# The last token tile in the ring buffer, another order of weight slabs, normalising two tiles ahead, and mask pieces between the statistics

## What was changed

The last tile moves from set 0 (misc) to set 1 (ring slot 2). The places of the weight pieces are given in the order misc, slot 2, slot 0, slot 1 for pieces 2, 3, 4, 5 and so on; piece 13 is put into misc, and from there on a piece takes the ring slot used longest ago. ScalarE normalises tile t + 2, not t + 1, after it has copied tile t, from tile 8 on. GpSimd starts mask pieces 10 to 15 after tiles 10, 11 and 12, and VectorE sums pieces 8 to 15 behind the statistics of tiles 10 to 13; pieces 4 to 7 are summed behind those of tiles 2, 3 and 4, and the second narrow slab is masked before tile 7's statistics, not after.

```diff
@@ -83,16 +83,20 @@
 
 
 
+
     last_misc = JA[7].pieces[1][0]
     slot_of = []
     for item in range(LAST_ITEM):
         if item < 2:
             slot_of.append(item)
-        elif item <= last_misc + 3:
-            slot_of.append([2, 0, 1, MISC_SLOT][(item - 2) % 4])
+        elif item < last_misc:
+            slot_of.append([MISC_SLOT, 2, 0, 1][(item - 2) % 4])
+        elif item == last_misc:
+            slot_of.append(MISC_SLOT)
         else:
-            slot_of.append(slot_of[item - 3])
-    assert slot_of[last_misc] == MISC_SLOT and MISC_SLOT not in slot_of[last_misc + 1:]
+
+            ages = {w: max(i for i in range(item) if slot_of[i] == w) for w in range(3)}
+            slot_of.append(min(ages, key=ages.get))
     slot_of.append(LAST_SLOT)
     out = []
     for item, where in enumerate(slot_of):
@@ -112,6 +116,9 @@
 
 
 SHARED = 4
+
+
+AHEAD = 8
 
 
 BACKLOG = {7: [0, 1, 2, 3], 9: [4, 5, 6, 7], 11: [8, 9], 13: [10, 11],
@@ -328,7 +335,7 @@
 
 
 
-    XSET = [0, 1, 2] * 4 + [0, 1, 0, 0]
+    XSET = [0, 1, 2] * 4 + [0, 1, 0, 1]
 
     def xprev(t):
 
@@ -338,7 +345,9 @@
     def xuse(t):
         return sum(XSET[e] == XSET[t] for e in range(t))
 
+    LAST_IN_MISC = max(t for t in range(NT) if XSET[t] == 0)
     LAST_IN_RING = max(t for t in range(NT) if XSET[t] == 1)
+    assert LAST_IN_MISC == 14 and LAST_IN_RING == 15
 
     def xf(t):
         return (misc[:, 0:8192], ring[:, 2 * SLOT:3 * SLOT], xT[:, 12 * D:14 * D])[XSET[t]].bitcast(F32)
@@ -494,16 +503,17 @@
                     normalised(t)
                 if t == 8:
                     mask_of(8, 2)
-                if t == LAST_IN_RING:
-                    g.wait_ge(c_xn, LAST_IN_RING + 1)
-                    g.wait_ge(c_xq, LAST_IN_RING + 1 - SHARED)
+                if 10 <= t <= 12:
+                    mask_of(2 * t - 10, 2)
+                if t == LAST_IN_MISC:
+                    g.wait_ge(c_xn, LAST_IN_MISC + 1)
+                    g.wait_ge(c_xq, LAST_IN_MISC + 1 - SHARED)
                     a_piece(JA[2], 0)
-            mask_of(10, 6)
+            g.wait_ge(c_xn, LAST_IN_RING + 1)
+            g.wait_ge(c_xq, LAST_IN_RING + 1 - SHARED)
             a_piece(JA[2], 1)
             mask_of(16, 8)
             a_piece(JA[3], 0)
-            g.wait_ge(c_xn, NT)
-            g.wait_ge(c_xq, NT - SHARED)
             made = 24
             for j in range(3, len(JA)):
                 if made < NPIECE:
@@ -745,6 +755,10 @@
                                   AF.Identity, bias=S("mrB", t),
                                   scale=S("rB", t)).then_inc(c_fa, 1)
 
+            def ahead(t):
+
+                return min(t + 1 if t < AHEAD else t + 2, NT - 1)
+
             normalised(0)
             tg = 0
             d = 0
@@ -773,8 +787,9 @@
                                       ).then_inc(c_ev, 1)
                         ev += 1
                         u += 1
-                    if kind == "tp" and t + 1 < NT:
-                        normalised(t + 1)
+                    if kind == "tp":
+                        for e in range(ahead(t - 1) + 1, ahead(t) + 1):
+                            normalised(e)
                 elif kind == "h":
                     t = tiles[0]
                     if t % 4 == 3:
@@ -1091,15 +1106,19 @@
             mask_of(0, 4)
             token_stats(1)
             masked(JA[0], 0)
-            for t in range(2, 6):
+            token_stats(2)
+            mask_of(4, 2)
+            token_stats(3)
+            mask_of(6, 1)
+            token_stats(4)
+            mask_of(7, 1)
+            token_stats(5)
+            token_stats(6)
+            masked(JA[1], 0)
+            for t in range(7, NT):
                 token_stats(t)
-            mask_of(4, 4)
-            token_stats(6)
-            token_stats(7)
-            masked(JA[1], 0)
-            for t in range(8, NT):
-                token_stats(t)
-            mask_of(8, 8)
+                if 10 <= t <= 13:
+                    mask_of(2 * t - 12, 2)
             masked(JA[2], 0)
             masked(JA[2], 1)
             mask_of(16, 8)
```

## What the kernel has to compute

```
x = x + layernorm(attn(layernorm(x)))      # x: (16384, 4096) float32, eps 1e-5
x = x + layernorm(ffn(layernorm(x)))

attn(x) = x @ (W * M).T                    # W 4096 x 4096; M: 32 x 32 blocks, a block is
                                           # kept where its int32 mask sums to more than 0
ffn(x)  = x @ baseW.T + low rank part      # logits = x @ gateW.T, top 2 of 28 experts, softmax,
                                           # rank 8 products with lora_A and lora_B, scaled by 2
```

## Baseline

| what | value |
|---|---|
| time, median of 3 runs | 2117.49 us (2115.96 to 2121.61) |
| the profiled execution | 2118.3 us, span of its slowest core 2116.8 us |
| TensorE busy | 1970.3 us, 93% |
| VectorE, ScalarE, GpSimd busy | 766.8, 532.1, 137.6 us |
| TensorE busy in 0:50, 50:100, 100:150 us | 4.84, 25.73, 31.64 us |
| in 150:200, 200:250, 250:300 us | 47.35, 32.00, 45.55 us |
| granted TensorE clock in 220:240 us | 0.55 |
| DMA share in 100:150, 150:200, 200:250 us | 0.71, 0.55, 0.57 |
| L482, GpSimd's half of a tile | 5.44 us each |
| L439, mask piece from issue to landing, median | 7.4 us |
| ring<-wtw, half a wide slab from issue to landing, median | 20.3 us |

### Its profile

How to read it: one execution, slowest core, us unless ns; L and a number is a source line. 1 busy time by engine, 2 the same in 40 slices (tenths; PEclk the granted TensorE clock), 3 DMA queues, 4 the chain that set the end, 5 groups by cost and what they waited for, 6 DMA issues and landing times.

```text
span 2116.8 us, 27689 instructions; the slowest of 8 cores (2105.1 to 2116.8 us)
## 1 busy us (share of the span) xinstructions
PE 1970.3 (93%) x10528; PEld 1002.5 (47%) x10528; DVE 766.8 (36%) x1608; ACT 532.1 (25%) x1257; POOL 137.6 (7%) x150
## 2 busy tenths in 40 slices
PE   1569699999999999999999999999999999999896
PEld 1458644444444444444574445444446444444342
DVE  4583354412224326188438664000005132100054
ACT  2566311111111111132322124221111111111144
POOL 1154100000000000000000000000000000000000
PEclk9779899999999999999999999999999999999998
DMA  9975588836459948589868996554424898749785
GB/s 204 275 205 140 118 140 152 150 80 112 85 104 155 153 99 257 103 225 250 227 127 209 258 261 148 102 97 95 82 50 126 206 246 235 176 83 207 172 287 205
DMA packets 81523, 349.64 MB, mean 165 GB/s; under 512 B 8944, under 2 KB 41712, under 8 KB 61040
## 3 DMA queue, kind: packets, MB, share of 16 engines
q0 software_dynamic: 19296, 150.68, 42.1%
q1 hardware_dynamic: 25488, 165.72, 23.5%
q10 hardware_dynamic: 36608, 31.47, 4.6%
HBM read 416.71 MB, written 81.79 MB: 236 GB/s over the span
## 4 chain that ended last, share of the span: by engine, by line
PE 82%; DMA 9%; DVE 6%; issue 1%; ACT 1%; POOL 1%; DVEq 0%; POOLq 0%; ACTq 0%; SPq 0%
PE ps L698 75%; PE ps L676 3%; PE ps L710 2%; DMA ring<-bw 2%; DMA xT<-xp 2%; DMA ring<-wtn 2%; PE ps L663 2%; DVE bst L893 1%; DMA reg<-mk 1%; DVE ring L885 1%; DMA misc<-xp 1%; DMA ring<-wtw 1%; DVE msum L863 1%; DVE xT L957 1%; DVE bst L961 1%
## 5 line engine op out<-in xcount | busy, mean ns | idle before, releaser
L698 PE MATMUL ps<-ring,xT 128*128 128x512 bf16 (+1 forms) x8064 | 1672.5, 368 | 20.2 <-DMA ring<-bw 11.3
L698 PEld LDWEIGHTS ps<-ring,xT 128*128 128x128 bf16 x8064 | 793.0, 99 | 868.2 <-issue 34.6
L800 ACT ACTIVATE evs<-ps 128x512 bf16<-128x512 f32 (+1 forms) x256 | 146.0, 570 | 1290.4 <-PE ps L698 670.7
L885 DVE TENSOR_SCALAR ring<-ring,bm 128x512 bf16<-128x512 bf16 (+1 forms) x296 | 85.8, 368 | 257.3 <-DMA ring<-wtw 257.1
L863 DVE TENSOR_REDUCE msum<-reg 128x2 f32<-128x2048 bf16 x56 | 127.4, 2284 | 123.4 <-DMA reg<-mk 123.4
L802 ACT ACTIVATE ps<-ps 128x512 f32<-128x512 f32 (+1 forms) x272 | 153.5, 564 | 0.0
L771 ACT ACTIVATE xT<-ps 128x1024 bf16<-128x1024 bf16 x128 | 120.8, 1033 | 21.8 <-PE ps L663 21.2
L995 DVE COPY sst<-ps 128x28 f32<-128x28 f32 x16 | 2.9, 184 | 330.7 <-PE ps L676 330.7
L1065 DVE TENSOR_SCALAR misc<-xT,sst 128x2048 f32<-128x2048 bf16 x16 | 20.5, 1284 | 267.8 <-DMA y<-misc 267.6
L698 PE MATMUL ps<-misc,xT 128*128 128x512 bf16 x512 | 111.8, 379 | 0.0
L663 PE MATMUL ps<-ident,xT 128*128 128x128 bf16 x800 | 55.8, 235 | 52.7 <-ACT xT L731 48.2
(11 more groups left out here) (88 smaller groups left out, 731.2 us busy)
## 6 DMA issues: line engine op xcount, KB each, us to landing
ring<-bw POOLq DMA_DIRECT2D x29, 2048.0 KB, 16.5
ring<-wtw POOLq DMA_DIRECT2D x17, 2048.0 KB, 20.3
misc<-x SPq DMA_DIRECT2D x64, 512.0 KB, 11.3
reg<-mk POOLq DMA_DIRECT2D x56, 512.0 KB, 7.4
y<-misc SPq DMA_DIRECT2D x24, 1024.0 KB, 12.1
stga<-evs ACTq DMA_DIRECT2D x128, 128.0 KB, 6.8
xT<-stga SPq DMA_DIRECT2D x16, 1024.0 KB, 9.6
x1s<-xT SPq DMA_DIRECT2D x16, 1024.0 KB, 17.9
```

Of the source, the lines that this page charges most:

```text
L698: ins = pe.matmul(b[:, 0:nw], lhsT(t, k), w[:, (k - k0) * nw:(k - k0 + 1) * nw], start=(k == 0), stop=(k == KC - 1 and not low))
L800: sc.activation(out, p, AF.Copy, accum_out=acol[:, col:col + 1])
L885: ins = v.tensor_scalar(w3[:, p0:p1, b * 32:(b + 1) * 32], w3[:, p0:p1, b * 32:(b + 1) * 32], bm[:, c:c + 1], None, ALU.mult)
```

## Measured

Change in run time: -0.9%.

The changed kernel took 2098.63 us (median) against 2116.72 us before: ratio 0.991, interval 0.9889 to 0.9931. That is 18.1 us less, and the forecast was 2099.0 us. One of its four executions, in a disturbed state, is left out of the ratio; the medians in this document are over all executions of a kernel, and those over the undisturbed ones alone differ from them by at most 1.1 us.

The account below looks back on a forecast made before the run. TensorE bounds the kernel behind the first 280 us, so savings there reach the end: 14.5 + 4.46 + 1 = 20 us, less 1 to 3 for contention and 0 to 3 for misc's last slab; 2099 us, range 2089 to 2108.

Parts of the forecast that it names:

- Tile 15 earlier by 14.5 us: At the last token tile: its transposes start near 220 us instead of 234.45, saving 14.5 us.
- The mask's 4.46 us: At the first wide slab: mask pieces fetched between the statistics remove TensorE's wait, saving 4.46 us.
- 1 us of lower clock: In the early gap of TensorE: 1 us saved for the gap's lower clock.
- 1 to 3 us for contention: At tile 15's load: landing under contention may take back 1 to 3 us of the gain.
- The piece that takes misc last: Late slab piece now waits for a younger one, 27 us for 20 us load and 6 us masking: costs 0 to 3.
- mask pieces ahead of tile 13's statistics: VectorE waits for mask pieces 12 and 13, so tile 13's statistics end near 187 us instead of 177.
- pieces 12 and 13 issued at about 167 us: Mask pieces before tile 13's statistics: issue about 167 us, landing 177, sums 182.
- Two tiles ahead removes two waits of 2.1 and 2.2 us: TensorE's two small waits for ScalarE's normalising behind an eviction, 2.1 and 2.2 us, go with two tiles ahead.
- the way to a slower kernel, at 2122 us: ScalarE, waiting for statistics two tiles ahead, leaves PSUM full, costing more than the gap: 2122 us; chance of slower 0.02.
- The first wide slab, one piece in misc and one where tile 15 was, both in time: Misc piece loads from about 207 us, needed near 255; second goes where tile 15 was, needed 14 us later: no wait.

## Afterwards

### Why the prediction was right, and where its reasons were not

The forecast was 2099 us, 18.5 us below the 2117.49 us then known. Its sum was a tile 15 that would be transposed 14.5 us earlier (some 220 us instead of 234.45), a mask wait of 4.46 us that would go, and 1 us of lower clock: 20 us, less 1 to 3 us for contention and 0 to 3 us for the slab piece that uses misc last, so 14 to 19 us with the forecast near the upper end. Measured: 2098.63 us.

**The main cause.** The last token tile, tile 15, no longer waits for tile 14's buffer. Its transposes start at 217.77 us instead of 234.45, and the 15.07 us that TensorE had waited for them are gone. With this move alone, the mask pieces left ahead of the second slab load as they were, the kernel took 2106.32 us (before: 2115.95): 9.6 us, the largest single part of the 18.1. With everything but the move it took 2111.51 us (before: 2114.96): the tile's wait stayed, at 13.98 us, only the mask's 4.46 us went, and 3.5 us were gained.

The first wide slab needs both tile 15 and its mask, and this is why the move does not pay its 15 us in full. With the move alone TensorE waited 6.67 us at the slab, for the mask. With the six late mask pieces issued behind the slab's second load the wait was 17.52 us and the time 2115.31 us: the whole gain of the move lost by the order of the loads. With the late pieces put between the tiles' statistics (the spread), on top of the move, the slab waited for nothing, but it started at 263.53 us against 262.78 and the kernel took 2104.90 us against 2106.32, a difference within the intervals: the mask pieces now delay the tiles by about as much as they had delayed the slab.

The rest came from the early order, in which VectorE sums mask pieces 4 to 7 between the statistics of tiles 2 to 4 and masks the second narrow slab one tile sooner. Added to the move and the spread it took the kernel from 2104.90 to 2098.27 us.

The first wide slab's start decides the time; behind it every kernel takes nearly the same:

| kernel | first wide slab, us | wait before it, us | median, us | median minus start |
|---|---|---|---|---|
| before | 276.85 | 4.46 | 2116.72 | 1839.9 |
| the tile moved, mask pieces behind the second slab load | 273.56 | 17.52 | 2115.31 | 1841.8 |
| all but the move | some 270.8 | 0 | 2111.51 | some 1840.7 |
| the tile moved, mask pieces ahead of it as before | 262.78 | 6.67 | 2106.32 | 1843.5 |
| moved, mask spread, nothing else | 263.53 | 0 | 2104.90 | 1841.4 |
| all but the spread, mask pieces behind the second slab load | 259.69 | 14.91 | 2101.68 | 1842.0 |
| all but two tiles ahead | 255.23 | 0 | 2098.27 | 1843.0 |
| the whole change | 254.99 | 0 | 2098.63 | 1843.6 |

The starts are those of each kernel's profiled core, and the kernels ran in three groups whose kernels before took 2114.96 to 2116.72 us, so the last column is good to a few us only.

**Tile 15 earlier by 14.5 us: right in kind, a little small, and by two errors that offset each other.** It was 16.7 us, 217.77 against 234.45. VectorE does wait for mask pieces ahead of tile 13's statistics, later than forecast: they start at 186.38 us where 182 was expected, and GpSimd has normalised tile 13 at 197.6 us, not 193. So the load of tile 15 starts 4.7 us late. But it takes 11.34 us, where landing at 212 to 214 from 193 allowed it 19 to 21 us. The contention that was to take back 1 to 3 us did not show: in the five other kernels with the tile moved the load took 9.8 to 11.9 us. That the two errors nearly cancel is luck.

**The mask's 4.46 us: right as a term of the whole sum, but not a price of its own.** From the start of tile 15's transposes to the wide slab 42.4 us passed before and 37.2 after, 5.2 us less, so the term came out. But how much the mask costs depends on the other parts: TensorE waited 4.46 us for it before the change, 6.67 us with only the tile moved, and 17.52 us with the mask pieces behind a slab load as well. And the 4.46 us was the slowest core's; the other seven waited between nothing and 3.54 us.

**The early order was not priced: a term was missing.** The prediction gives the statistics of tiles 2 to 7 no say. The kernel that lacks this, and two tiles ahead, took 2104.90 us; the one that lacks only two tiles ahead took 2098.27 us: 6.6 us. GpSimd reaches mask pieces 8 and 9 at 131.0 instead of 140.4 us, VectorE has piece 9 at 157.74 instead of 166.55, and everything behind it moves with it. The forecast had pieces 12 and 13 issued at about 167 us, and the landing times it states are 9 to 10 us; they were issued at 171.46, on the chain behind piece 9, which took 26.04 us to land. In the kernel without the early order piece 9 took about as long, but all of it came later: tile 11's statistics start there at 169.05 us instead of 160.24.

**Two tiles ahead removes two waits of 2.1 and 2.2 us: so it did, but not for a gain.** A wait of 7.13 us came in their place. ScalarE stands 19.93 us waiting for tile 11's statistics, and TensorE waits meanwhile for PSUM that ScalarE has not yet read. With one tile ahead the small waits are back, the 7.13 us is gone, and the kernel took 2098.27 us, the same. The prediction named this stall of ScalarE as the way to a slower kernel, at 2122 us. It came, but cost nothing measurable: tile 15 comes when its load and its statistics allow, and with one tile ahead the wide slab starts at 255.23 us against 254.99.

**The first wide slab, one piece in misc and one where tile 15 was, both in time: right.** VectorE begins to mask them at 228.28 and 242.08 us, and TensorE needs them at 254.99 and 268.80.

**The piece that takes misc last: 0 to 3 us, right.** TensorE waits 2.42 us for it at 713.40 us.

**From the slab's start to the end.** The slab starts 21.9 us earlier. Behind it TensorE waits 19.5 us in all, against 15.7 before: 3.8 us are given back, 2.42 of them at 713.40. The lower clock was a little under-counted: TensorE is busy 2.7 us less, where 1 us was forecast. The spans of the two profiled cores differ by 19.8 us and the medians by 18.1.

**What stays open.** First, whether the spread is needed at all. The one run that takes only the spread out of the change (2101.68 us) has the mask pieces behind the second slab load, and that place alone cost 9.0 us in another pair of kernels. The full change without the spread and with the pieces ahead of that load was not run. In the kernel with only the tile moved and the pieces ahead, 39.9 us passed from the first late piece's issue to the slab's start; from the 203.3 us at which GpSimd is free in the kernel with all but the spread, that would put the slab at some 243 us, and the narrow slab's matmuls end at 244.8. This is an estimate from two traces, and it is some 10 us earlier than the 254.99 of the change. Second, without the spread, the early order and two tiles ahead together took the moved kernel from 2115.31 to 2101.68 us. There GpSimd could normalise tile 15 at 197.28 us instead of 216.88, and ScalarE did not first have to see TensorE's long run of matmuls through. I take two tiles ahead for the cause of most of that, but the two were not run apart in that setting. So two tiles ahead may be worth something in a kernel without the spread.

### What to carry to other kernels

When a stage needs two chains of work, read both to their ends before pricing either: the wait that shows behind the longer one is only what sticks out of it. To see what a part of a change is worth, run it alone and run the change without it; here the move gave 9.6 us alone and some 13 us as the last part added (2111.51 to 2098.63). And when a part is run alone, check that all the rest stands in the order of before: with the late mask pieces on the other side of one slab load, the same move gave nothing. Put the small transfers that a chain of waits hangs on ahead of the large prefetches of the same queue.

### What the runs showed of the hardware

Mask pieces of 512 KB landed in 7.1 us at the median, and yet in 26.04 us when issued at 131 us, and in 22.20 and 28.37 us behind a slab load of 2048 KB in two of the kernels. Behind the slab load the kernels show why: the first piece was summed 19.9 us after its issue there, and 8.6 us after it when issued ahead of the slab. The slab load that stood in front landed at 240.1 us, the first piece by 243.37. The Trainium skill, "DMA: Bandwidth & Descriptors", section "Two DMAs through the same engine are not ordered", says that within one queue of one DMA engine descriptors start in order, though they can finish out of it. By that rule a small piece behind 2048 KB waits for it, and the two runs agree (19.9 against 8.6 us).

For the piece issued at 131 us no slab load was in front, but the DMA engines were full, 0.97 of the stretch after the change, with tile loads of 2048 KB from SyncE started at 131.16, 139.23 and 145.23 us:

```profile
130.00:160.00 30.00, 27.81 (x272) 25.25 (x270) 10.65 (x15) 13.55 (x19) 13.64 (x6) 0.94 0.97 266
```

A tile load of 2048 KB took 17.93 us before, from 208.17 us. Over 208 to 226 us the DMA share was 0.91, and a slab load of 2048 KB started 6 us earlier was in flight. After, the same tile took 11.34 us, with a share of 0.78 over 197 to 209 us and no slab load beside it. So a transfer's landing time is to be read with what else is in flight. No run varies that alone, and what the other cores load at that moment was not separated either.
